# A four-layer transformer-like kernel: the attention stage's side work placed at other half-steps, and layer 0's output bias added by VectorE

### What is the reference?

```python
# layer 0: s
_, h = jax.lax.scan(step, init, jnp.swapaxes(Bx, 0, 1))
out = jnp.einsum('bsn,on->bso', h, Wo) + bo
x = x + s * g                               # g = silu of a mixture of experts
# layer 2: s
q, k = _rope(x @ Wq), _rope(x @ Wk); v = x @ Wv     # grouped heads
scores = jnp.einsum('bhqd,bhkd->bhqk', q, k) / jnp.sqrt(jnp.float32(D))
p = jax.nn.softmax(scores, axis=-1)
s = (p @ v).reshape(B, S, D) @ Wo
# layer 2: g
logits = x @ gate_w.T + gate_b              # all but the two largest set to -inf
gate_score = jax.nn.softmax(logits, axis=-1)
expert_out = jnp.einsum('bsd,edo->bseo', x, expert_w) + expert_b
g = _silu(jnp.einsum('bseo,bse->bso', expert_out, gate_score))
x = x + s * g
```

### What was edited?

In layer 0's last stage the bias is loaded onto all 128 partitions, the matmuls with the row of ones go, and VectorE adds the bias in PSUM with one more operation for each batch, before the multiplication.

In layer 2 the table `OFF` gets other half-steps: taken modulo 32, two items of `misc` now stand two half-steps apart nearly everywhere. All items but `m1` and `lg` are taken one half-step late, and so is the copy of the output bank (`O`). VectorE's `bn_stats`, the sum behind tanh and the addition to `X` are halved over two half-steps, the normalization is quartered over four, and the steps of the router get a table. DMA issues and GpSimd's work are moved by up to four half-steps to fit. The computation of layer 2 is otherwise the same.

```diff
@@ layer 0
-    bo = sb("bo", [1, D], c=ph0)
+    bo = sb("bo", [P, D], c=ph0)
-                mm(own, HT[:, q * P:(q + 1) * P, b], M["l0_wo"][:], stop=False)
-                last = mm(own, rk("ones")[0:1, :], bo[:], start=False)
+                last = mm(own, HT[:, q * P:(q + 1) * P, b], M["l0_wo"][:])
...
+            V.wait_ge(s0_m, b + 1)
+            tt(tokens(bank[b][:]), tokens(bank[b][:]), bo[:].unsqueeze(1).to_broadcast([P, NQ, D]), ALU.add
+               ).then_inc(sx0, 1)
             V.wait_ge(silu0, b + 1)
-            V.wait_ge(s0_m, b + 1)
+            V.wait_ge(sx0, 2 * b + 1)
             tt(sg, sg, tokens(bank[b][:]), ALU.mult).then_inc(sx0, 1)
@@ layer 2: places
-    H0, H1 = -LEAD - 38, NH + LEAD + 20
-    OFF = {"xnT": -22, "q": -21, "qs": -19, "k": -17, "ks": -14, "lg": -12, "v": -6, "gT": -1, "m0": 9, "m1": 17,
-           "f0": 21, "f1": 23, "m2": 25, "f2": 27, "f3": 29, "m3": 33, "wo": LEAD + 50}
-    LATE = ("q", "qs", "k", "ks", "f0", "f1", "f2", "f3")
+    H0, H1 = -LEAD - 56, NH + LEAD + 24
+    OFF = {"xnT": -22, "q": -20, "qs": -18, "k": -15, "ks": -13, "lg": -11, "gT": 0, "v": 6, "m0": 8, "m1": 16,
+           "f0": 22, "m2": 24, "f1": 26, "f2": 28, "f3": 30, "m3": 34, "wo": LEAD + 51}
+    LATE = tuple(n for n in OFF if n not in ("m1", "lg"))
...
+    ROUTE_AT = (-10, -9, -8, -8, -7, -6, -6, -5, -5, -3)
@@ layer 2: ScalarE
-            s = (h - 3) // 2
-            if h % 2 and s % 4 == 3 and 0 <= s < 16 * NB:
+            s = (h - 4) // 2
+            if h % 2 == 0 and s % 4 == 3 and 0 <= s < 16 * NB:
...
-            if (b := batch_at(h, 31)) is not None:
+            if (b := batch_at(h, 32)) is not None:
                 A.wait_ge(*misc_taken("f3", b))
@@ layer 2: VectorE
-            if (b := batch_at(h, -38)) is not None:
-                bn_stats(wl, b).then_inc(*dve3.one("stats"))
-            if (b := batch_at(h, -37)) is not None:
-                V.wait_ge(*dve3.at("stats", b))
+            for half in range(2):
+                if (b := batch_at(h, half - 56)) is not None:
+                    for q in (2 * half, 2 * half + 1):
+                        last = V.bn_stats(wl["st"][:, q, :], X[:, b * NQ + q, :])
+                    last.then_inc(*dve3.one(f"stats{half}"))
+            if (b := batch_at(h, -54)) is not None:
+                V.wait_ge(*dve3.at("stats1", b))
                 bn_aggr(wl).then_inc(*dve3.one("aggr"))
-            if (b := batch_at(h, -35)) is not None:
-                V.wait_ge(*pool3.at("rstd", b))
-                normed(wl, b).then_inc(*dve3.one("xn"))
+            for q in range(NQ):
+                if (b := batch_at(h, q - 34)) is not None:
+                    V.wait_ge(*pool3.at("rstd", b))
+                    ts(wl["xn"][:, q, :], X[:, b * NQ + q, :], wl["mv"][:, q, 0:1], wl["rstd"][:, 1, q:q + 1],
+                       ALU.subtract, ALU.mult).then_inc(xn_sem, 1)
...
-                if (b := batch_at(h, -11 + i // 2)) is not None:
+                if (b := batch_at(h, ROUTE_AT[i])) is not None:
...
-            if (b := batch_at(h, 33)) is not None:
-                V.wait_ge(th_sem, b + 1)
-                stt(th[b % 2][:], th[b % 2][:], 1.0, gt[:], ALU.add, ALU.mult).then_inc(a_sem, 1)
+            for half in range(2):
+                if (b := batch_at(h, 34 + half)) is not None:
+                    V.wait_ge(th_sem, b + 1)
+                    own = th[b % 2][:, 2 * half:2 * half + 2, :]
+                    stt(own, own, 1.0, gt[:, 2 * half:2 * half + 2, :], ALU.add, ALU.mult).then_inc(a_sem, 1)
             if (b := misc_at(h, "wo")) is not None:
-                V.wait_ge(a_sem, b + 1)
+                V.wait_ge(a_sem, 2 * b + 2)
                 stt(th[b % 2][:], tokens(misc[:]), 0.5, th[b % 2][:], ALU.mult, ALU.mult).then_inc(taken, 1)
-                V.wait_ge(*misc_taken("wo", b))
-                tt(x_tiles(b), x_tiles(b), th[b % 2][:], ALU.add).then_inc(x2_done, 1)
+            for half in range(2):
+                if (b := batch_at(h, LEAD + 53 + half)) is not None:
+                    V.wait_ge(*misc_taken("wo", b))
+                    own = X[:, b * NQ + 2 * half:b * NQ + 2 * half + 2, :]
+                    tt(own, own, th[b % 2][:, 2 * half:2 * half + 2, :], ALU.add).then_inc(x2_done, 1)
```

More of the change, by code:

```diff
@@ L409, in build @@
     S.dma_start(WB[:], a["l0_w2"]).then_inc(*w0_sem.one(16))
-    S.dma_start(bo[:], a["l0_bo"]).then_inc(*w0_sem.one(16))
+    S.dma_start(bo[:], a["l0_bo"].to_broadcast([P, D])).then_inc(*w0_sem.one(16))
     S.dma_start(M["l0_wo"][:], a["l0_wo"]).then_inc(*w0_sem.one(16))
@@ L714, in finish @@
             sg = sg0[b % 4][:]
+            V.wait_ge(s0_m, b + 1)
+            tt(tokens(bank[b][:]), tokens(bank[b][:]), bo[:].unsqueeze(1).to_broadcast([P, NQ, D]), ALU.add
+               ).then_inc(sx0, 1)
             V.wait_ge(silu0, b + 1)
-            V.wait_ge(s0_m, b + 1)
+            V.wait_ge(sx0, 2 * b + 1)
             tt(sg, sg, tokens(bank[b][:]), ALU.mult).then_inc(sx0, 1)
-            V.wait_ge(sx0, b + 1)
+            V.wait_ge(sx0, 2 * b + 2)
             tt(x_tiles(b), x_tiles(b), sg, ALU.add).then_inc(x0_done, 1)
@@ L972, in build @@
     made, taken = sem("misc_made"), sem("misc_taken")
-    dve3 = Events(sem("at_vector"), ("stats", "aggr", "xn"))
+    dve3, xn_sem = Events(sem("at_vector"), ("stats0", "stats1", "aggr")), sem("at_normed")
     pool3 = Events(sem("at_pool"), ("var", "rstd", "q3", "qhi", "qlo", "k3", "khi", "khm", "ks"))
     rec_sem, ao_sem = sem("at_rec"), sem("at_ao")
-    qs_load, qm_load, den_out, den_in, rec_out, rec_in, od_load = (
-        sem(n) for n in ("spread_q", "spread_max", "den_out", "den_in", "rec_out", "rec_in", "dense_o"))
+    qs_load, den_out, den_in, rec_out, rec_in, od_load = (
+        sem(n) for n in ("spread_q", "den_out", "den_in", "rec_out", "rec_in", "dense_o"))
+    qm_load = [sem(f"spread_max{k}") for k in range(2)]
     steps2 = ROUTER["masked"]
+    ROUTE_AT = (-10, -9, -8, -8, -7, -6, -6, -5, -5, -3)
     r2 = Events(sem("at_router"), steps2[1:])
@@ L1000, in attention_pe @@
                 if n % 16 == 0:
-                    PE.wait_ge(qm_load, 16 * (n // 16 + 1))
+                    PE.wait_ge(qm_load[n // 16 % 2], 16 * (n // 32 + 1))
             for j in js:
@@ L1027, in attention_pe @@
             if (b := misc_at(h, "xnT")) is not None:
-                PE.wait_ge(*dve3.at("xn", b))
+                PE.wait_ge(xn_sem, NQ * (b + 1))
                 turned(misc, lambda q: wl["xn"][:, q, :]).then_inc(made, 1)
@@ L1100, in attention_act @@
                     if i >= 2:
-                        A.wait_ge(qm_load, 16 * (i - 1))
+                        A.wait_ge(qm_load[i % 2], 16 * (i // 2))
                     A.activation(nm[:, i % 2, :], misc[0:16, 0:P], ACT.Identity, scale=-1.0).then_inc(taken, 1)
-            if (b := batch_at(h, -9)) is not None:
+            if (b := batch_at(h, -7)) is not None:
                 A.wait_ge(*r2.at("shift", b))
@@ L1113, in attention_act @@
                     if q == 0:
-                        A.wait_ge(a_sem, b)
+                        A.wait_ge(a_sem, 2 * b)
                     A.copy(gt[:, q, :], misc[:, 0:D]).then_inc(taken, 1)
-            if (b := batch_at(h, 31)) is not None:
+            if (b := batch_at(h, 32)) is not None:
                 A.wait_ge(*misc_taken("f3", b))
                 if b >= 2:
-                    A.wait_ge(x2_done, b - 1)
+                    A.wait_ge(x2_done, 2 * (b - 1))
                 A.activation(th[b % 2][:], gt[:], ACT.Tanh, scale=0.5).then_inc(th_sem, 1)
@@ L1168, in attention_dve @@
                     route(name, wl, None, wl["w8"][:]).then_inc(*r2.one(name))
-            if (b := batch_at(h, 33)) is not None:
-                V.wait_ge(th_sem, b + 1)
-                stt(th[b % 2][:], th[b % 2][:], 1.0, gt[:], ALU.add, ALU.mult).then_inc(a_sem, 1)
+            for half in range(2):
[3 more added lines that the diff above has]
+                    stt(own, own, 1.0, gt[:, 2 * half:2 * half + 2, :], ALU.add, ALU.mult).then_inc(a_sem, 1)
             if (b := misc_at(h, "wo")) is not None:
-                V.wait_ge(a_sem, b + 1)
+                V.wait_ge(a_sem, 2 * b + 2)
                 stt(th[b % 2][:], tokens(misc[:]), 0.5, th[b % 2][:], ALU.mult, ALU.mult).then_inc(taken, 1)
-                V.wait_ge(*misc_taken("wo", b))
-                tt(x_tiles(b), x_tiles(b), th[b % 2][:], ALU.add).then_inc(x2_done, 1)
-            if (b := batch_at(h, LEAD + 41)) is not None:
+            for half in range(2):
[3 more added lines that the diff above has]
+                    tt(own, own, th[b % 2][:, 2 * half:2 * half + 2, :], ALU.add).then_inc(x2_done, 1)
+            if (b := batch_at(h, LEAD + 43)) is not None:
                 V.wait_ge(den_in, 16 * (b + 1))
@@ L1199, in attention_pool @@
                 G.tensor_tensor(wt[:, e, :], wt[:, e, :], scb[:, k % 2, :], ALU.mult).then_inc(sc_done, 1)
-            if (b := batch_at(h, -36)) is not None:
```

(25 more changed lines are left out.)

### What does the profiler show before the change?

The page is one execution under the profiler, slowest core; times in us unless marked ns, Lnnn a source line. Parts: engine busy times, 40 slices in busy tenths (PEclk is TensorE's granted clock), DMA queues, the critical chain, the costliest instruction groups (busy, mean ns, idle before and its releaser), DMA issues.

```text
span 1616.3 us, 22222 instructions
## 1 busy us (share of the span) xinstructions
PE 1207.5 (75%) x6242; PEld 658.0 (41%) x6242; DVE 915.1 (57%) x2500; ACT 736.2 (46%) x1911; POOL 494.7 (31%) x469
## 2 busy tenths in 40 slices
PE   5201999996964888888789788655669989888980
PEld 3100777764332334234244243151225555545550
DVE  5642777745464687787787777066434243534214
ACT  4442666642210275666666667422123453443444
POOL 1275344402104323433433431025731111111120
PEclk7555999955785598789999899676579999999995
DMA  9411122130103222332333331000110000000005
GB/s 329 141 53 49 55 57 59 52 111 1 52 26 85 47 93 37 106 90 62 104 91 62 100 95 44 9 9 33 52 38 26 25 24 27 27 25 27 22 22 158
DMA packets 74069, 102.07 MB, mean 63 GB/s; under 512 B 15353, under 2 KB 52770, under 8 KB 73506
## 3 DMA queue, kind: packets, MB, share of 16 engines
q1 hardware_dynamic: 63602, 80.08, 18.1%
q0 software_dynamic: 9344, 20.07, 3.7%
q10 hardware_dynamic: 1008, 0.51, 0.1%
HBM read 71.25 MB, written 30.29 MB: 63 GB/s over the span
## 4 chain that ended last, share of the span: by engine, by line
PE 61%; DVE 14%; POOL 9%; issue 7%; ACT 5%; DMA 3%; SPq 1%; ACTq 0%; DVEq 0%; POOLq 0%
PE bank L101 55%; DVE qmax L1134 5%; PE bank L195 5%; POOL x_scr L1760 4%; POOL x_scr L659 4%; DVE ub L98 1%; DMA yk<-y_scr 1%; DVE X L92 1%; ACT ex L1080 1%; PE bank L1660 1%; DVE q_l L92 1%; DVE hT L634 1%; ACT xT L1704 1%; DVE XE L95 1%; ACT ST L530 1%
## 5 line engine op out<-in xcount | busy, mean ns | idle before, releaser
L1134 DVE TENSOR_REDUCE qmax<-bank 128x1 f32<-128x512 f32 x512 | 328.7, 684 | 106.8 <-PE bank L101 101.5
L1080 ACT ACTIVATE ex<-bank 128x512 f32<-128x512 f32 x512 | 277.7, 594 | 177.7 <-PE bank L101 176.7
L101 PE MATMUL bank<-QS,KS 32*128 32x512 f32 x512 | 140.1, 538 | 62.3 <-DVE qmax L1134 52.1
L98 DVE SCALAR_TENSOR_TENSOR ub<-ST,decay,BXT 128x8 f32<-128x8 f32 x511 | 115.0, 225 | 97.8 <-ACT ST L530 79.0
L1765 POOL DMA_INDIRECT y_scr<-yb,di x72 | 70.3, 976 | 317.9 <-ACT yb L1722 313.3
L530 ACT ACTIVATE ST<-ub 128x8 f32<-128x8 f32 x512 | 106.0, 207 | 125.3 <-DVE ub L98 105.7
L101 PE MATMUL bank<-KS,QS 24*128 24x512 f32 x512 | 149.3, 551 | 15.3 <-DVE qmax L1134 9.8
L101 PE MATMUL bank<-ex,VA 128*32 128x512 f32 x1024 | 154.9, 681 | 0.0
L101 PEld LDWEIGHTS bank<-QS,KS 32*128 32x128 f32 x512 | 54.4, 198 | 202.5 <-ACT ex L1080 192.0
L92 DVE TENSOR_TENSOR vy<-ge,bank 128x512 f32<-128x512 f32 x72 | 49.5, 687 | 141.6 <-PE bank L101 125.4
L664 POOL DMA_INDIRECT y_scr<-yb,di x72 | 68.8, 956 | 112.3 <-ACT yb L561 110.0
(11 more groups left out here) (299 smaller groups left out, 2209.8 us busy)
## 6 DMA issues: line engine op xcount, KB each, us to landing
ST<-gate_d SPq DMA_DIRECT2D x32, 512.0 KB, 5.6
x_scr<-in_fill SPq DMA_DIRECT2D x2, 4680.0 KB, 18.7
xb<-x_scr SPq DMA_DIRECT2D x144, 65.0 KB
yk<-y_scr SPq DMA_DIRECT2D x16, 512.0 KB, 4.0
QS<-qhl SPq DMA_DIRECT2D x96, 64.0 KB
w<-in_l_w SPq DMA_DIRECT2D x16, 256.0 KB, 4.5
scb<-in_l_s SPq DMA_DIRECT2D x16, 256.0 KB, 5.7
y_scr<-yb,di POOLq DMA_INDIRECT x144
```

The lines of the kernel that those rows point to most:

```text
L98: return V.scalar_tensor_tensor(out=o, in0=x, scalar=s, in1=y, op0=op0, op1=op1)
L101: return PE.matmul(o, l, r, start=start, stop=stop)
L1080: A.activation(ex[:, n % 8, :], se_bank[n % 3][:], ACT.Exp, scale=SM_SCALE).then_inc(ex_sem, 1)
L1134: V.tensor_reduce(qmax[:, b % 2, r, 4 * g + q:4 * g + q + 1], sc_bank[j % 3][:], AX_X, ALU.max).then_inc(mx_sem, 1)
```

### How long did it take before?

| | before |
|---|---|
| median of three runs | 1627.15 us (1622.46 to 1627.6) |
| profiled execution, its own time | 1617.6 us |
| span of its records | 1616.3 us |
| mean granted TensorE clock, share of full speed | 0.826 |
| TensorE (PE) busy | 1207.5 us, 75% |
| VectorE (DVE) busy | 915.1 us, 57% |
| ScalarE (ACT) busy | 736.2 us, 46% |
| GpSimd (POOL) busy | 494.7 us, 31% |
| chain of waits: matmuls of the common helper, L101 | 55% |
| chain of waits: row maxima, DVE L1134 | 5% |

### What happened to the run time?

New time over old: 1.0354, so slower.

The change made the kernel slower: 1686.1 us (median of four, 1672.5 to 1692.1) against 1627.4 us. The ratio is 1.0354, with a 95% interval of 1.0288 to 1.0421.

The account below looks back on a forecast made before the run. It took TensorE, then VectorE, to bound layer 0's last stage, and the TensorE-VectorE score-tile exchange and low clock to cost time in layer 2. 1627 - 14 (layer 0) - 20 (layer 2) = 1593 us, range 1571 to 1611.

Parts of the forecast that it names:

- Layer 0, 14 us less: Layer 0's last stage: bias matmuls go, VectorE becomes the limit at about 3.3 us a batch; about 14 us off.
- the change thins this crowd: Layer 2, VectorE 9.38 of 10 us busy: TensorE waits less; with clock, 2.5 to 3 us a batch, about 20 us.
- nothing was to be had: Layer 2's experts' stretch: TensorE is 9.60 of 10 us busy at full clock, so no gain was expected there.
- The low clock was to shrink: Layer 2, about 10 us at granted clock 0.52 behind the VectorE crowd: 1 to 2 us less for each batch.
- The named way to a slower kernel: Layer 2's shared bank: late copies make TensorE wait 0.4 us at each of 17 items, 54 us over eight batches; slower: 0.04.

### Why was the prediction wrong?

The main cause of the slowdown is the place of the side work against the product with V. The new table put 14 of a batch's 17 items of the shared bank into the half-steps that hold this product; before, only four stood there (this place, odd or even, is called parity below). TensorE's work then alternates between a heavy half-step and one with score tiles alone, the three banks did not even that out, and two half-steps with an expert's item take 5.08 us instead of 4.07. With the addition to X put back in one piece the changed kernel took 1660.0 us. With, beyond that, all side work one half-step later it took 1597.8 us, 62 us less (68 us by the ratios, 1.0246 and 0.9827). The kernel before, with only its side work one half-step later, took 45 us more, 1668.7 against 1623.5 us. In the traces a repeating batch took 61.0 us before and 72.6 us after the change, 68.2 us with the addition whole, and 61.0 us with the half-step on top; in the kernel before that one half-step took it from 61.0 to 68.2 us.

- **Layer 0, 14 us less: right.** The bias in VectorE instead of by matmuls alone took the kernel to 1604.0 from 1620.9 us. VectorE became the limit with 3.18 us for a batch (3.3 were forecast). Its last addition to X started at 362.8 us instead of 379.6.
- **Layer 2, "the change thins this crowd", 20 us less: here the prediction failed.** It forecast 2.5 to 3 us less for each repeating batch; a batch took 11.6 us more. It counted how VectorE's operations lie beside each other and took TensorE's part as given. It did not ask which TensorE work shares a half-step with each item after the move. The stretch in which it said that nothing was to be had, the experts' at full clock with TensorE 9.60 of 10 us busy, is where the change cost most plainly, 1.01 us for each two half-steps: such a stretch had nothing to gain but much to lose.
- **The additions to X were taken to be free to move.** In two halves at later places they ran beside GpSimd's gate products, mostly lasted 2.1 to 2.6 us instead of 0.41 where they met one, and kept VectorE 19.8 us longer in all. Put back in one piece, 0.69 us each, they gave back 26 us by the medians of separate series (1686.1 and 1660.0), or 17.5 us by the ratios to the kernel before (1.0354 and 1.0246), whose intervals just overlap. The Trainium skill says why in "SBUF — State Buffer", section "SBUF: two separate sides": a VectorE operation with two inputs in SBUF and a GpSimd operation that reads SBUF exclude each other, and the second one blocks until the first ends. The trace agrees: an addition started at 725.64 us beside a product that ran from 725.32 to 727.67 us, and ended at 727.95.
- **The low clock was to shrink; it did not.** After the blocked additions, with TensorE busy 2.73 of 5 us, the granted clock was at or near 0.50 for almost 20 us, where it had been for about 10. Over whole executions its mean was 0.806 to 0.825 in the four runs of the changed kernel and 0.824 to 0.832 in the four with the addition whole, so the low clock goes in part with the additions. From one trace no more can be said: from 620 to 980 us the mean was 0.91 in the kernel before, but 0.86 in the one with only layer 0 changed, the same as in the changed kernel. What the clock cost was not measured by itself and is part of the losses given here.
- **The named way to a slower kernel came near the time, 1667 us against 1686.1, for a wrong reason; that is luck.** Copies a half-step late were to make TensorE wait at the shared bank. In the kernel that took 1597.8 us every such copy was still late. From 620 to 980 us the changed kernel's matmuls waited 6.3 us for operations that empty the shared bank, and 68.6 us for the row maxima.
- **What is left of the idea.** With the parity mended and the addition whole, the kernel stood at 0.9827 of the kernel before (0.9784 to 0.9869), where layer 0's part alone gave 0.9899 (0.9859 to 0.9940). About 0.7%, some 12 us, may be the spreading's gain, but the intervals overlap, and it is not settled: a repeating batch took 61.0 us with the spreading and 61.0 and 62.3 us in the two traces without it, nothing like the 2.5 to 3 us forecast.

The sum of the loss in us at a time of 1624 before, by the ratios: -16 for layer 0, +68 for parity, +17.5 for the additions, -12 for the rest, which makes +57; measured were +59. The last term was worked out as what is left and is no measurement of its own.

### What carries over to other kernels?

In a walk where each step mixes periodic work of several kinds, write down for every step what *each* engine gets, modulo all the periods, before moving anything; "evenly spaced" in one engine's list can be "all on top of each other" in another's. If two engines that feed each other both wait more after a change while their operations cost the same, look for alternation and not for added work. Before an elementwise VectorE operation with two SBUF inputs is moved or halved, look at what GpSimd does at the new place.

### What did the runs show of the hardware?

With the lead, the distance in half-steps between the two kinds of score tiles, made 16 instead of 17, single runs of one kernel went from 1655.7 to 1716.2 us, and from 1626.8 to 1750.2 us with the addition whole. The two kinds of score tiles, of 32 and 24 rows, ran side by side (0.50 us each, started 0.01 us apart) while their row groups differed, and started 0.34 us apart when they were the same. The Trainium skill, "TensorE: Matmul & The Clock Gate", section "Why this matters for your kernels", says that small matmuls on distinct row groups run concurrently; the traces agree, also for two shapes that differ. So an odd lead was a condition of the kernel before that nothing in its text says. With equal row groups the traces also show a lower granted clock (0.76 and 0.70 from 620 to 980 us, with TensorE busy 331 and 336 of 360 us), and the mean clock of single runs went from 0.761 to 0.836.

The hardware profile books the time that a VectorE operation is held up by GpSimd as its own busy time (2.60 us for an operation of 0.41). VectorE's busy time was 936.6 us in the changed kernel and 917.4 us with the addition in one piece: some 19 us of standing still look like work.
